# Softmax probabilities weighted on VectorE instead of GpSimd

## The diff under test

VectorE multiplies each quarter's probabilities by the reciprocals right behind computing them, with a wait for the reciprocal to be written. GpSimd's multiplication goes, and so does the semaphore between them. `order` is unchanged: its "weigh" steps now do nothing.

```diff
-            def weigh(i, n):
-                pool.wait_ge(AT["ri_ready"], 4 * i + n + 1)
-                nc.gpsimd.tensor_tensor(pC[:, n, :, 0:NPATCH], pC[:, n, :, 0:NPATCH], bc(riC[:, n, :], 2, NPATCH),
-                                        ALU.mult).then_inc(AT["p_ready"], 1)
...
                     if step[0] == "rope":
                         rope(i + 1, step[1])
-                    if step[0] == "weigh":
-                        weigh(i, step[1])
...
             def total(i, n):
                 dve.wait_ge(AT["e_ready"], 4 * i + n + 1)
                 ch.link(v.tensor_reduce(suC[:, n, :], pC[:, n, :, 0:NPATCH], AX.X, ALU.add))
-                v.reciprocal(riC[:, n, :], suC[:, n, :]).then_inc(AT["ri_ready"], 1)
+                ch.link(v.reciprocal(riC[:, n, :], suC[:, n, :]))
+                v.tensor_tensor(pC[:, n, :, 0:NPATCH], pC[:, n, :, 0:NPATCH], bc(riC[:, n, :], 2, NPATCH), ALU.mult).then_inc(AT["p_ready"], 1)
```

More of the change, by code:

```diff
@@ L398, in tower @@
         AT = {n: sem(f"att_{n}") for n in ("x2_ready", "x_ps", "xhi_ready", "x_ready", "proj_ps", "t_ready", "qk_pool", "kx_ready",
-                                           "qx_ready", "v_ps", "v_ready", "s_ps", "st_ready", "sub_ready", "e_ready", "ri_ready",
+                                           "qx_ready", "v_ps", "v_ready", "s_ps", "st_ready", "sub_ready", "e_ready",
                                            "p_ready", "pt_ready", "y_ps", "y_ready", "o_ps", "h_ready", "zero_ready")}
```

## The program it belongs to

```python
h = _L0_tok_ref(x, ...)
h = h + _L0_attn_ref(_layernorm(h))
h = h + _L0_ffn_ref(_layernorm(h), ...)
h = h + _L1_attn_ref(_layernorm(h), ...)   # 16 heads of 16, causal
h = h + _L1_ffn_ref(_layernorm(h), ...)    # causal attention (16 query, 4 key heads of 64), then MoE
# in both attentions, after the rotation of q and k:
scores = jnp.where(mask, einsum(q, k) * scale, -inf)
p = jax.nn.softmax(scores, axis=-1)
out = einsum(p, v)
```

## The kernel as it stood

| | |
|---|---|
| Median of 3 runs | 793.74 us (791.64 to 794.18) |
| Profiled execution | 791.79 us, span 790.0 us |
| TensorE busy | 654.9 us (83%) |
| VectorE busy | 489.4 us (62%) |
| ScalarE busy | 328.0 us (42%) |
| GpSimd busy | 291.9 us (37%) |
| Mean granted TensorE clock | 0.922 |
| Chain that ended last, by engine | PE 52%, DVE 20%, issue 14%, POOL 7%, DMA 4%, ACT 3% |

### Profiler output for the unedited kernel

How to read it: one execution, slowest core, us unless ns; L and a number is a source line. 1 busy time by engine, 2 the same in 40 slices (tenths; PEclk the granted TensorE clock), 3 DMA queues, 4 the chain that set the end, 5 groups by cost and what they waited for, 6 DMA issues and landing times.

```text
span 790.0 us, 11654 instructions
## 1 busy us (share of the span) xinstructions
PE 654.9 (83%) x4451; PEld 622.9 (79%) x4451; DVE 489.4 (62%) x1009; ACT 328.0 (42%) x709; POOL 291.9 (37%) x337
## 2 busy tenths in 40 slices
PE   4998956999999869499898989799997433899995
PEld 4998836999999859388887888798887433899994
DVE  5667654566748568177877683918635651577773
ACT  4454422535435342647451515052232200767661
POOL 0124451537355553031526260602501362044444
PEclk9999976999999979699999999999998855999998
DMA  8354319800000002000100000000300036345632
GB/s 284 102 154 131 110 23 300 158 1 1 1 1 1 1 1 75 6 1 1 55 1 1 2 1 1 1 1 0 134 0 1 1 120 228 145 156 171 240 104 64
DMA packets 30520, 54.92 MB, mean 70 GB/s; under 512 B 5538, under 2 KB 22690, under 8 KB 29186
## 3 DMA queue, kind: packets, MB, share of 16 engines
q1 hardware_dynamic: 28082, 46.71, 19.2%
q0 software_dynamic: 2384, 7.49, 2.6%
HBM read 38.42 MB, written 15.77 MB: 69 GB/s over the span
## 4 chain that ended last, share of the span: by engine, by line
PE 52%; DVE 20%; issue 14%; POOL 7%; DMA 4%; ACT 3%; SPq 1%; POOLq 0%; ACTq 0%; DVEq 0%
PE ps L1361 9%; PE ps L1362 9%; PE ps L1363 9%; PE ps L1521 8%; PE ps L1551 7%; DVE t_rope L880 5%; PE ps L1505 5%; DVE work_a L759 1%; POOL out L686 1%; DVE s_att L896 1%; DVE soft_small L904 1%; DVE xn_rows L810 1%; DVE soft_small L899 1%; POOL wff_lo L566 1%; DMA w_even<-in_wexp 1%
## 5 line engine op out<-in xcount | busy, mean ns | idle before, releaser
L596 POOL TENSOR_TENSOR a_lo<-work_b,a_hi 128x384 fp32r<-128x384 f32 x64 | 70.9, 1115 | 75.1 <-ACT a_hi L1174 75.0
L1521 PE MATMUL ps<-s_att,v_spread 128*128 128x96 f32 x512 | 64.1, 289 | 19.9 <-issue 10.9
L1521 PEld LDWEIGHTS ps<-s_att,v_spread 128*128 128x128 f32 x512 | 63.1, 205 | 20.7 <-issue 20.7
L1361 PE MATMUL ps<-wtok_hi,xa_hi 128*128 128x256 f32 x192 | 59.6, 310 | 10.0 <-DVE xa_lo L716 8.4
L1505 PEld LDWEIGHTS ps<-q_att,k_spread 128*128 128x128 f32 x512 | 66.7, 203 | 1.5
L1181 ACT ACTIVATE work_b<-ps,vecs 128x384 f32<-128x384 f32 x64 | 37.2, 581 | 69.4 <-DVE work_b L833 27.9
L1505 PE MATMUL ps<-q_att,k_spread 128*128 128x96 f32 x512 | 65.7, 285 | 0.0
L839 DVE TENSOR_TENSOR work_b<-work_b 128x384 f32<-128x384 f32 x60 | 38.0, 634 | 32.6 <-ACT work_b L1181 32.6
L1361 PE MATMUL ps<-wff_hi,a_hi 128*128 128x256 f32 x192 | 54.3, 283 | 2.8 <-POOL a_lo L596 2.8
L1362 PE MATMUL ps<-wtok_lo,xa_hi 128*128 128x256 f32 x192 | 54.8, 285 | 0.0
L1363 PE MATMUL ps<-wtok_hi,xa_lo 128*128 128x256 f32 x192 | 54.8, 285 | 0.0
(11 more groups left out here) (248 smaller groups left out, 1945.9 us busy)
## 6 DMA issues: line engine op xcount, KB each, us to landing
xs<-zero_row SPq DMA_DIRECT2D x2, 3072.0 KB, 24.3
x_raw<-in_x SPq DMA_DIRECT2D x11, 512.0 KB, 3.5
w_even<-in_wexp SPq DMA_DIRECT2D x4, 1024.0 KB, 6.8
w_even<-in_wexp SPq DMA_DIRECT2D x8, 512.0 KB, 5.4
w_odd<-in_wexp SPq DMA_DIRECT2D x4, 1024.0 KB, 6.4
rest_rows<-xs SPq DMA_DIRECT2D x8, 387.0 KB, 3.5
xs_rows<-xs SPq DMA_DIRECT2D x8, 384.0 KB, 4.1
wtok_raw<-in_wtok SPq DMA_DIRECT2D x4, 512.0 KB, 5.5
```

The costliest lines, as they stand in the source:

```text
L596: nc.gpsimd.tensor_tensor(al[:, c % 4, :], accB[:, c % 4, :], ah[:, c % 4, :].bitcast(F32), ALU.subtract).then_inc(FB["lo_ready"], 1)
L1361: mm(dst, w[0], x[0], start=first, stop=False, skip_group_check=mixed)
L1521: ins = mm(ps[:, 4 + 2 * n + hp, b * 96:(b + 1) * 96], vC[:, 4 * q + b, hp * P:(hp + 1) * P], src, start=True, stop=True)
```

## Measured

Run time went up by 2.2%.

| | before | after |
|---|---|---|
| Median | 792.97 us (4 runs, 791.64 to 794.18) | 809.26 us (4 runs, 808.16 to 813.15) |
| Ratio | | 1.0215 (95%: 1.0175 to 1.0255) |
| Profiled execution, span | 791.79 us, 790.0 us | 808.16 us, 806.2 us |
| VectorE, GpSimd busy | 489.4, 291.9 us | 509.7, 270.3 us |
| Mean granted TensorE clock | 0.922 | 0.918 |

A forecast was written before the change was run, and what follows sets the result against it. TensorE is busiest, but TensorE and a gapless VectorE stretch in turn set each attention block's end. Terms +11.2, +3.4, +1.1 and -1.5 gave +14.2 us, cut to 13.6: 807.3 us predicted, range 803.0 to 811.0.

The forecast's parts named there:

- Four multiplications a block: Blocks 3 to 6: all four multiplications stand ahead of TensorE's values, 4 x 4 x 0.70 = 11.2 us.
- The 0.70 us: VectorE's sum and reciprocal: each multiplication waits for its reciprocal and adds about 0.58 us, costing 0.70 us.
- GpSimd's work was off the path: GpSimd's 32 multiplications of 0.83 us: no block 5 transpose waited; waits of 0.25 and 0.54 us only in last and short blocks.
- Blocks 1 and 2: Two multiplications ahead of the first transpose back, 1.4 us each, third transpose some 0.3 us late: 3.4 us for both blocks.
- Block 7's number: Block 7 loses 2.8 us and regains the 1.7 us wait through GpSimd from reciprocal to transpose: +1.1 us.
- Block 0: ScalarE's wait for the w2q_raw load: VectorE has the first weighted tile about 1.5 us earlier, so -1.5 us.
- The forecast sum: All blocks' terms together: +14.2 us, taken as 13.6 us.
- The cut: VectorE may lose less beside an idler GpSimd, so 13.6 us was taken instead of 14.2.

## Afterwards

### Why the direction and the size were right, and where steps of the sum were off

**The main cause: in blocks 3 to 6 VectorE paces the kernel, and each multiplication lengthens its stretch by 0.70 us.** In these blocks it goes without a gap from the first rotation to the fourth, and TensorE's values and outputs start only behind it. Four multiplications a block were forecast at 2.8 us. VectorE's stretch from the first rotation to the third grew by 2.85 to 2.87 us in each of the four blocks, in block 5 from 6.55 to 9.40 us, of which 2.8 us are the multiplications. Four blocks make 11.4 us of the 16.3. With VectorE weighing in these four blocks alone the kernel took 806.12 us against 792.83 before. With it weighing in the other four alone it took 794.46 us, a ratio of 1.0026 (0.9987 to 1.0064).

The 0.70 us itself is a mean that came out by two offsets. The forecast took 0.58 us for the operation and 0.12 us for the wait for the reciprocal. In the trace the operation moves the next one by 0.47 us where VectorE runs alone, and by 0.65 us where it runs beside GpSimd's addition, which was not foreseen. From start to start, the two of a pair so cost 0.77 and 0.63 us.

**It is the place and not the amount of work.** With all 32 multiplications on VectorE, but standing in blocks 3 to 6 together with the transposes back behind the fourth rotation, where TensorE is busy with its values, the kernel took 795.38 us, a ratio of 1.0015 (0.9992 to 1.0039). Moving the two transposes that stood ahead takes 1.2 us a block off the stretch. That was not timed alone, but four times 1.2 us is less than half of the 11.4 us, so the multiplications themselves must be hidden in part at least.

**GpSimd's work was off the path, as forecast.** With GpSimd weighing as before and VectorE doing a multiplication of the same shape besides, the kernel took 811.15 us, against 809.26 and 812.02 us with the change, and VectorE's rotations stood 4.70 us apart in both. That kernel lacks the gain in block 0 told below, so the two times agree only within their spread of 4 to 5 us.

**Blocks 1 and 2 were right: 1.7 us each forecast.** Block 1 lost 1.5 us ahead of its outputs and 0.3 us in them (the shift went from -3.66 us at its scores to -2.18 at its outputs and -1.90 at the next scores). Block 2 lost 1.5 us ahead of its outputs.

**Block 7's number was right by luck.** It was forecast at +1.1 us: all four multiplications lost, 2.8 us, less 1.7 us read as the wait through GpSimd from reciprocal to transpose. The shift of its outputs against its scores is +0.9 us. But only two multiplications stand ahead of the first transposes back, the other two are hidden behind TensorE's outputs (5.89 us before, 5.85 after), and the way through GpSimd was 1.2 us and not 1.7, from the first reciprocal at 595.77 to the transpose at 596.97. From the first sum to the transpose VectorE took 1.77 us before (595.20 to 596.97) and 2.68 us after (610.99 to 613.67).

**Block 0 was mis-sized: -1.5 us forecast, about -3.5 us measured.** The load of the second attention's weights waits for the first weighted tile. It was put at the difference of the two multiplications. In five traces where VectorE weighs block 0, ScalarE takes up the loaded weights at 315.16 to 315.46 us; in three where GpSimd does, at 318.43 to 318.76 us. The issue of the load moved by 2.2 us (310.79 to 308.55), and the rest of the 3.5 us came between issue and use, 6.74 us instead of 7.97. The forecast had no term for that. Of the 2.2 us, 0.9 are that VectorE reached its first sum earlier: at 306.84 to 307.25 us in the five traces, at 307.82 to 308.16 in the three. The change does nothing before that sum, so why it came earlier stays open. The granted clock over 296 to 308 us does not separate the two groups: it was 1.00 in the five and 0.90, 0.97 and 1.00 in the three.

**The step that was missing: TensorE's clock.** The forecast had no term for it. In the trace after the change, outputs ran partly at 1.2 GHz in blocks 2 and 6, where the trace before has them at 2.4 GHz: block 2's took 9.00 instead of 7.37 us, and block 6's projection 12.24 instead of 10.56 us. The first is 1.6 us and the second 1.7. In blocks 3, 4 and 6 the last projections and the values behind VectorE's stretch ran partly at 1.2 GHz too, with TensorE busy and the chain running through them: from the third rotation to the outputs it took 8.81 to 8.83 us there (421.59 to 430.42, 466.10 to 474.92 and 567.99 to 576.80), against 8.12 to 8.18 us in these blocks before and in block 5 after. That is 0.7 us each. Block 4 had lost 0.6 us at 1.2 GHz in its scores before (the granted clock was 0.50 from 446 to 448 us) and does not now, so its step of 2.92 us is VectorE's only on balance. Together the clock costs about 4.8 us.

It is no accident of one trace. The projections behind the outputs of blocks 5 and 6 took 24.2 to 25.8 us together in the five traces with VectorE's added work ahead of TensorE's values, and 21.1 to 22.8 us in the three without it. The outputs of one of blocks 1 and 2 took 9.00 us in all six traces where VectorE had added work there, and none did in the two others, the kernel before and the one that changes blocks 3 to 6 alone. The mean granted clock was 0.905 to 0.918 in ten runs of the change, and 0.916 to 0.927 in 31 runs of the kernel before; it also counts the waits, where a low clock cost nothing in block 5. TensorE now waits 1.87 and 1.71 us for VectorE in the second attention where the later of these was 0.93 us.

The account is then -3.7 (block 0), +3.2 (ahead of the outputs and in them, blocks 1 and 2), +11.4 (blocks 3 to 6), +0.9 (block 7), +4.8 (clock) and -0.5 (behind the attention), which is the 16.2 us between the two spans up to rounding. The forecast sum was 14.2, cut to 13.6. The two errors, 2 us too little gained in block 0 and 4.8 us of clock not counted, went against each other, which is why 807.3 us came out near: in its size the forecast had luck. The cut was wrong outright: it took VectorE to be quicker beside an idler GpSimd. A multiplication that ran beside GpSimd's addition took 0.72 us instead of 0.56.

**What stays open:** whether and how VectorE's longer stretches bring the work at 1.2 GHz; the traces show only that the two came together. Small matmuls in TensorE's waits raised the clock there from 0.79 to 1.00 in block 5, but it stayed at 0.86 in that block's outputs, and the time, 810.58 against 812.02 us, did not differ by more than its spread.

### What to carry to other kernels

The durations alone would have advised this move: the operation is a third shorter on VectorE, 0.56 against 0.84 us, and VectorE is busy for only 62% of the span. What decides is whether the engine that gets it has a gap where it gets it. Read that from its timeline between two handovers to the pacing engine. Size the operation by its cost from start to start, with the wait for its operand, and look at what runs on the neighbouring engine at that moment (0.63 us alone and 0.77 us beside GpSimd's addition here, where the operation itself reads 0.56). If it must move, put it behind the last product that the other engine waits for: here that took 795.38 us instead of about 810.

### What the runs showed of the hardware

- VectorE and GpSimd slow each other when both multiply or add tiles in SBUF: VectorE's multiplication took 0.56 us alone and 0.72 us beside GpSimd's addition, and GpSimd's had a median of 837 ns before and of 1,204 ns in the kernel where VectorE multiplied as well. VectorE's rotations, with one input in PSUM, did not lengthen GpSimd's additions so: two of those took 1.98 to 2.00 us beside rotations and 2.28 us where the multiplication fell among them. The Trainium skill, "SBUF — State Buffer", section "Who interferes with whom", says that a VectorE instruction with two SBUF inputs contends with a GpSimd instruction that reads SBUF. These traces agree, with +0.16 us on one side and +0.37 us on the other.
- TensorE's granted clock over 16 us of waits and projections in block 5 was 0.79, made of its two levels, and 1.00 with 58 small matmuls a block put into the waits. The Trainium skill, "TensorE: Matmul & The Clock Gate", section "What's actually happening", says that the gate is set by how busy the engine has been recently. By that rule, this trace agrees in the waiting stretch. The 0.86 of the outputs, where TensorE is busy 25.00 of 25 us in both, was not moved by it, and no run here explains it.
